# Attention with local blocks on one core: neighbouring ring slots share a score matmul, six buffers for the split and the turned probabilities, and half of the high-part casts on VectorE

## The chip, the cores and the metric

The kernel runs on one core of one Trainium2 chip. The metric is the device time of one execution in microseconds. A core has TensorE (PE in the rows; PEld is its weight load), VectorE (DVE), ScalarE (ACT), GpSimd (POOL) and SyncE (SP), which issues DMAs.

## The reference

Three layers run over x of shape 4 x 2048 x 256: a ternary feed-forward layer, attention, and the feed-forward layer again, each with a layernorm ahead and a residual. The change touches the attention alone:

```
q = einsum('bld,dhk->blhk', x, Wq) / sqrt(64)      # 16 heads of 64
k, v likewise;  g = sums of x over groups of 16 tokens
side_k, side_v = g @ Wk, g @ Wv                     # 128 side keys per batch
k_cat = [left block, own block, right block, side_k]   # 4 x 128 keys per block of 128 queries
logits = qb . k_cat + bias        # bias -1e9 where |distance| > 127 or outside the sequence
m = max(logits.max, 0);  p = exp(logits - m) / (sum exp(logits - m) + exp(-m))
y = p . v_cat;  out = y @ Wo
```

The first block of a batch has no left keys and the last one no right keys.

## The kernel before

The two feed-forward phases go over all tokens before and after the attention phase. The attention phase goes over 64 blocks of 128 queries, 16 for each of four batches, and in each over 16 heads. A pair of block and head is a **unit** u; its scores are 128 x 512 (128 x 384 in the first and last block of a batch). The keys and values of the last four blocks lie in a ring of four slots, and a fifth slot, SIDE, holds the side keys (`kr`, `vr`). Every f32 operand of a matmul is split into a high and a low f16 part, and a product is three matmuls: high times high, high times low, low times high.

The order of the work is written out by hand, one program per engine, each stepping over u; the offsets are `SCORE_AHEAD` 4, `EXP_AHEAD` 3, `SPLIT_AHEAD` 2, `TURN_AHEAD` 1 and `PV_LAG` 2. In its step u

- TensorE computes, at each fourth u, the scores of units u+4 to u+7, two heads at a time on the two halves of the array's rows (L1079, L1082); then pieces of the block's projections and turns, spread over the 16 steps by the table `PIECES`; then the values of unit u-2 (L1100);
- VectorE adds the mask and takes the maximum of unit u+4 (L1300, `largest`), then makes the low halves of the projections (L1292) and the smaller steps of layernorm and softmax;
- ScalarE casts the exponentials of unit u+2 to f16, the high half (L1254, `split_high`), takes the exponentials of unit u+3 (L1241), and evicts the high halves of the projections (L1213);
- GpSimd subtracts the high half of unit u+2 from the exponentials to get the low half (L978, `split_low`);
- SP turns both halves of unit u+1 by one DMA transpose (L947).

Scores and exponentials have four buffers each (`NBUF`), the split halves eight (`NPARTS`), the turned ones four. Work is held together by counting semaphores: `largest` of u+4 waits until `split_low` has read the buffer of u; a transpose of u waits for the low half and for the values of u-4. In `scores` (L1070 to L1076) neighbouring key tiles that lie in neighbouring ring slots are joined into one matmul; the tiles stand in the order left, side, own, right. Before the first unit, SP runs one transpose per split buffer, one after the other (L956).

Of the kernel before, what the change touches and what calls it, by code (L numbers as in the profile page):

```python
# [43 lines left out]
class Persistent:  # L44


    def __init__(self, nc, ctx):
# [13 lines left out]
        self.mask = sb("mask", [P, 4 * P], BF16)  # L61
# [14 lines left out]
def prepare(nc, w, x_in, wq, wk, wv, wo, w_up, w_down):  # L76
# [3 lines left out]
    with ExitStack() as ctx:  # L80
# [50 lines left out]
        def _(pool):  # L131
# [16 lines left out]
            for tile, sign in ((LEFT, -1), (RIGHT, 1)):  # L148
# [64 lines left out]
        def _(pe):  # L213
            pe.wait_ge(consts_ready, 5)
# [478 lines left out]
def attention_phase(nc, w):  # L693
# [27 lines left out]

    PIECES = [[(V1, 0)], [(V1, 1)], [(Q0, 0)], [(Q0, 1)], [(XTR, 0), (Q1, 0)], [(Q1, 1)], [(K0, 0)], [(K0, 1), (YT1, 0)],
# [25 lines left out]
    with ExitStack() as ctx:  # L748
# [21 lines left out]
        pt = [sb(f"probsT{n}", [P, 2 * 4, P], F16) for n in range(NBUF)]  # L770
# [5 lines left out]
        y = [sb(f"y{n}", [P, HD // 2], F32) for n in range(2)]  # L776
# [20 lines left out]
        phi_done = Events("phi_done")  # L797
        plo_done = Events("plo_done", NBUF)
        pv_done = Events("pv_done", NBUF + 1)
# [14 lines left out]
        class At:  # L814


            def __init__(self, b, i):
# [3 lines left out]
                self.eights = self.round * (U // NPARTS)  # L821
# [41 lines left out]
        class End(At):  # L863


            def __init__(self):
                self.first = self.last = False
                self.heads, self.halves, self.blocks = NBLK * H, NBLK * 2, NBLK
                self.eights = NBLK * H // NPARTS
# [53 lines left out]

        def columns(place):

            return slice(P if place == FIRST else 0, 3 * P if place == LAST else 4 * P)

        def tiles_of(at, v):

            j, place = v // H, place_of(at, v)  # L930
            tiles = [(LEFT, (j - 1) % RING), (SIDE_TILE, SIDE), (OWN, j % RING), (RIGHT, (j + 1) % RING)]
            return [(t, slot) for t, slot in tiles if (t, place) not in ((LEFT, FIRST), (RIGHT, LAST))]

        def turn_count(at, v):

            return (at.eights + v // NPARTS + 2) * 16

# [4 lines left out]
        def _(sp):  # L942
            def turn_probs(at, v):

                plo_done.wait(sp, at.heads + v)
                pv_done.wait(sp, at.heads + v - NBUF)
                sp.dma_start_transpose(pt[v % NBUF][:], parts_of[v % NPARTS][:].rearrange("p s n -> p (s n)")  # L947
                                       ).then_inc(turned[v % NPARTS], 16)
# [6 lines left out]
            for n in range(NPARTS):  # L955
                sp.dma_start_transpose(pt[n % NBUF][:], parts_of[n][:].rearrange("p s n -> p (s n)")).then_inc(turned[n], 16)  # L956
# [5 lines left out]
            for n in range(NPARTS):  # L962
                sp.wait_ge(turned[n], turn_count(end, n if n < TURN_AHEAD else n - NPARTS))
# [473 lines left out]
```

## Time and profile before

| what | value |
|---|---|
| median of 3 runs | 2376.45 us (2375.83 to 2380.56) |
| profiled execution | 2383.6 us |
| its span, from first to last instruction | 2381.9 us |
| mean granted TensorE clock | 0.982 of full speed; 1.00 in the attention stage |
| attention stage | about 444.8 to 2077.0 us |
| busy in the span: PE, DVE, ACT, POOL | 2133.8, 1889.1, 2158.8, 1641.8 us |

A row of the profile names a line of the kernel, an engine, an operation with its tiles, shapes and count, then busy time and mean duration. An instruction that overlaps the next one counts as busy in both, so the distance from start to start is the better measure of what it takes from its engine. "Idle before" is time in which the engine had nothing to do, with what ended it.

### The profile page before, as it was taken

Reading aid. Unit: us, or ns where it says so; the run is one execution under the profiler, and the core shown is the slowest. Engines: PE = TensorE matmul, PEld = TensorE weight load, DVE = VectorE, ACT = ScalarE, POOL = GpSimd, SP = SyncE. Lnnn points to the kernel's source line nnn. Section 1 sums busy time; section 2 is a strip of 40 time slices with the busy share of each in tenths; the row PEclk is TensorE's granted clock in tenths of the full one; section 3 lists DMA queues with packets and bytes.
Section 4 is the critical chain, followed back from the end, with each engine's and each line's share of the span. In section 5 each row is a group of like instructions: output and inputs, shape, how many; then the busy total and the mean of one; then the engine's idle time right before and its main releaser. Section 6 shows DMA issues by size and latency. Waiting matters only on the chain. (4 is left out here: it accounts for less than half of the span.)

```text
span 2381.9 us, 86866 instructions
## 1 busy us (share of the span) xinstructions
PE 2133.8 (90%) x34394; PEld 1692.7 (71%) x34394; DVE 1889.1 (79%) x4448; ACT 2158.8 (91%) x4422; POOL 1641.8 (69%) x1453
## 2 busy tenths in 40 slices
PE   1888885799999999999999999999999999979998
PEld 0555553578878777887877878787788788746666
DVE  6789996588888877887877888887787888768885
ACT  2988884599999999999999999999999999879997
POOL 0677775477777757777776777776677777656765
PEclk9999997899999999999999999999999999989999
DMA  5100000599999999999999999999999999901011
GB/s 187 60 0 0 0 0 1 93 168 171 166 170 167 169 164 162 170 172 163 170 170 164 168 174 169 171 168 169 164 169 169 171 168 170 162 10 36 26 35 36
DMA packets 1111260, 299.04 MB, mean 126 GB/s; under 512 B 1091440, under 2 KB 1109872, under 8 KB 1110896
## 3 DMA queue, kind: packets, MB, share of 16 engines
q1 hardware_dynamic: 1110896, 294.00, 80.0%
q8 instruction: 252, 4.13, 0.7%
q14 instruction: 112, 0.92, 0.1%
HBM read 14.68 MB, written 8.39 MB: 10 GB/s over the span
## 5 line engine op out<-in xcount | busy, mean ns | idle before, releaser
L978 POOL TENSOR_TENSOR probs_split<-probs,probs_split 128x512 f16<-128x512 f32 (+1 forms) x1026 | 1160.0, 1133 | 451.8 <-ACT probs_split L1254 451.8
L1300 DVE CUSTOM_DVE_ANT_0 probs<-score_ps,mask,neg_qk_scale 128x512 f32<-128x512 f32 (+1 forms) x1028 | 740.0, 720 | 140.7 <-PE score_ps L1082 138.3
L1241 ACT ACTIVATE probs<-probs,minus_max 128x512 f32<-128x512 f32 (+1 forms) x1027 | 715.6, 697 | 23.8 <-DVE minus_max L1300 22.9
L1254 ACT ACTIVATE probs_split<-probs 128x512 f16<-128x512 f32 (+1 forms) x1026 | 627.7, 612 | 14.2
L1100 PEld LDWEIGHTS y_ps<-v_parts,probsT 128*128 128x128 f16 x11922 | 456.4, 98 | 175.1 <-DMA probsT<-probs_split 108.6
L1100 PE MATMUL y_ps<-v_parts,probsT 128*128 128x64 f16 x11922 | 517.2, 193 | 66.6 <-DMA probsT<-probs_split 63.2
L1079 PE MATMUL score_ps<-k_parts,q_parts 64*128 64x128 f16 (+1 forms) x4524 | 380.0, 234 | 7.8 <-DVE minus_max L1300 5.4
L1082 PE MATMUL score_ps<-k_parts,q_parts 64*128 64x128 f16 (+1 forms) x4524 | 380.0, 234 | 0.0
L1079 PEld LDWEIGHTS score_ps<-k_parts,q_parts 64*128 64x128 f16 x4524 | 290.7, 94 | 50.0 <-DVE minus_max L1300 20.2
L1082 PEld LDWEIGHTS score_ps<-k_parts,q_parts 64*128 64x128 f16 x4524 | 290.7, 94 | 0.0
L1011 PE MATMUL item_ps<-b_xT,wk_split 128*128 128x128 f16 x3168 | 224.2, 222 | 18.1 <-DVE b_xT L1292 10.2
L1011 PE MATMUL item_ps<-b_xT,wq_split 128*128 128x128 f16 x3120 | 218.2, 220 | 0.1
L1011 PE MATMUL item_ps<-wo_split,yT_parts 128*128 128x256 f16 x1560 | 213.1, 273 | 3.9 <-DVE k_parts L1292 2.3
L1011 PE MATMUL item_ps<-wv_split,b_xT 128*128 128x512 f16 x786 | 212.5, 380 | 0.0
L1011 PEld LDWEIGHTS item_ps<-b_xT,wk_split 128*128 128x128 f16 x3168 | 184.5, 99 | 34.6 <-DVE b_xT L1292 14.1
L1241 ACT ACTIVATION_READ_ACCUMULATOR probs<-probs,minus_max 128x1 f32 x1027 | 194.1, 189 | 0.0
L384 POOL TENSOR_TENSOR hl_c<-h_c,hh_c 128x1024 f16<-128x1024 f32 x64 | 137.1, 2143 | 72.9 <-ACT hh_c L672 72.9
L1011 PEld LDWEIGHTS item_ps<-b_xT,wq_split 128*128 128x128 f16 x3120 | 178.6, 98 | 12.4 <-issue 10.1
L1011 PEld LDWEIGHTS item_ps<-wo_split,yT_parts 128*128 128x128 f16 x1560 | 134.1, 98 | 28.4 <-issue 10.1
L384 POOL TENSOR_TENSOR hl_a<-h_a,hh_a 128x1024 f16<-128x1024 f32 x64 | 136.9, 2149 | 22.3 <-ACT hh_a L672 22.3
L1292 DVE TENSOR_TENSOR q_parts<-item_ps,q_parts 128x512 f16<-128x512 f32 x130 | 89.8, 691 | 57.8 <-ACT q_parts L1213 57.6
L1292 DVE TENSOR_TENSOR v_parts<-item_ps,v_parts 128x512 f16<-128x512 f32 x140 | 96.5, 690 | 49.3 <-ACT v_parts L1213 48.7
(173 smaller groups left out, 4024.5 us busy)
## 6 DMA issues: line engine op xcount, KB each, us to landing
probsT<-probs_split SPq DMA_TRANSPOSE x1033, 4.1
out_x<-x_resident SPq DMA_DIRECT2D x16, 512.0 KB, 3.0
x_resident<-in_L_attn_x SPq DMA_DIRECT2D x14, 512.0 KB, 4.3
raw_up<-in_L_ffn_w_up SPq DMA_DIRECT2D x1, 1024.0 KB, 5.9
raw_down<-in_L_ffn_w_down SPq DMA_DIRECT2D x1, 1024.0 KB, 7.8
raw_q<-in_L_attn_Wq SPq DMA_DIRECT2D x1, 1024.0 KB, 9.7
raw_k<-in_L_attn_Wk SPq DMA_DIRECT2D x1, 1024.0 KB, 11.7
raw_v<-in_L_attn_Wv SPq DMA_DIRECT2D x1, 1024.0 KB, 13.5
```

What stands on the lines that cost most here:

```text
L384: nc.gpsimd.tensor_tensor(hs[LO][b][:, f], h[:, f], hs[HI][b][:, f], ALU.subtract).then_inc(hlo_ready, 1)
L978: nc.gpsimd.tensor_tensor(parts_of[v % NPARTS][:, LO, cols], probs[v % NBUF][:, cols], parts_of[v % NPARTS][:, HI, cols], ALU.subtract).th ...
L1011: last = nc.tensor.matmul(out, left(k, a), right(k, b), start=(k == 0 and m == 0), stop=(k == n - 1 and m == 2))
L1079: even = nc.tensor.matmul(score_ps[v % NBUF][:, t * P:(t + n) * P], qs[0:DH, j % 2, q_part, cols], kr[0:DH, slot:slot + n, k_part, cols], ...
L1082: odd = nc.tensor.matmul(score_ps[v % NBUF + 1][:, t * P:(t + n) * P], qs[DH:P, j % 2, q_part, cols], kr[DH:P, slot:slot + n, k_part, cols ...
L1100: last = nc.tensor.matmul(out, pt[v % NBUF][:, 4 * a + t, :], vr[:, slot, b, h * DH:(h + 1) * DH], start=(n == 0), stop=(n == len(passes) ...
L1241: nc.scalar.activation(probs[v % NBUF][:, cols], probs[v % NBUF][:, cols], ACT.Exp, bias=bias[:, j % 2, h:h + 1], scale=-1.0, accum_out=su ...
L1254: nc.scalar.activation(parts_of[v % NPARTS][:, HI, cols], probs[v % NBUF][:, cols], ACT.Copy).then_inc(phi_done.sem, 1)
L1292: nc.vector.tensor_tensor(dst, src, hi, ALU.subtract).then_inc(lo_done, 1)
L1300: nc.vector.tensor_tensor_reduce(out=probs[v % NBUF][:, cols], in0=score_ps[v % NBUF][:, cols], in1=w.mask[:, cols], scale=w.neg_qk_scale[ ...
```

## The change

- The tiles of a unit stand in an order that depends on its ring slot, so that more of them lie in neighbouring slots, and the mask holds the tiles for each of these orders. In the first and the last block of a batch the tile that is left out now always stands first.
- The split and the turned probabilities have six buffers each; in the first and the last block of a batch six tiles are turned in place of eight.
- Of every four units, the high half of the second and of the fourth is cast by VectorE, ahead of `largest` in the same step; ScalarE casts the other two.
- The values of a unit are computed three steps behind (`PV_LAG` 3), and y has one buffer in place of two.

```diff
-        self.mask = sb("mask", [P, 4 * P], BF16)
+        self.mask = sb("mask", [P, 8 * P], BF16)
...
-            for tile, sign in ((LEFT, -1), (RIGHT, 1)):
+            for tile, sign in ((0, -1), (2, 1), (4, 1), (5, -1)):
...
+    SIDE_LAST, RIGHT_FIRST, OWN_FIRST = ORDERS = ((LEFT, OWN, RIGHT, SIDE_TILE), (RIGHT, LEFT, OWN, SIDE_TILE),
+                                                  (OWN, RIGHT, LEFT, SIDE_TILE))
+    MASK_OF = {SIDE_LAST: 0, RIGHT_FIRST: 4, OWN_FIRST: 3}
...
-    SCORE_AHEAD, EXP_AHEAD, SPLIT_AHEAD, TURN_AHEAD, PV_LAG = 4, 3, 2, 1, 2
+    SCORE_AHEAD, EXP_AHEAD, SPLIT_AHEAD, TURN_AHEAD, PV_LAG = 4, 3, 2, 1, 3
     NBUF = 4
-    NPARTS = 8
+    NPARTS = 6
+    CAST_BY_DVE = (1, 3)
...
-        pt = [sb(f"probsT{n}", [P, 2 * 4, P], F16) for n in range(NBUF)]
+        pt = [sb(f"probsT{n}", [P, 2 * 4, P], F16) for n in range(NPARTS)]
...
+        def order_of(at, v):
+
+            place = place_of(at, v)
+            if place == INNER and (v // H) % RING == 0:
+                return OWN_FIRST
+            return RIGHT_FIRST if (v // H) % RING == RING - 1 and place != FIRST else SIDE_LAST
...
-                pv_done.wait(sp, at.heads + v - NBUF)
-                sp.dma_start_transpose(pt[v % NBUF][:], parts_of[v % NPARTS][:].rearrange("p s n -> p (s n)")
-                                       ).then_inc(turned[v % NPARTS], 16)
+                pv_done.wait(sp, at.heads + v - NPARTS)
+                sp.dma_start_transpose(pt[ring(at, v)][:, turned_tiles(at, v)], flat(at, v)).then_inc(turned[ring(at, v)], 16)
...
+            def split_high(at, v):
+
+                if v % 4 not in CAST_BY_DVE:
+                    return
+                cols = columns(place_of(at, v))
+                exp_done.wait(dve, at.heads + v)
+                dve.wait_ge(turned[ring(at, v)], turn_count(at, v - NPARTS))
+                nc.vector.tensor_copy(parts_of[ring(at, v)][:, HI, cols], probs[v % NBUF][:, cols]
+                                      ).then_inc(phi_done[v % 4], 1)
...
                 for u in range(U):
                     j, h = divmod(u, H)
+                    split_high(at, u + SPLIT_AHEAD)
                     largest(at, u + SCORE_AHEAD)
```

On VectorE, in an inner block around the steps 4 to 7, where the two Q evictions and the one of the turned x stand (q_parts, b_xT), these rows stood before; the "ISA" row with the mask is the maximum, the one behind it its read-out:

```order
L1300 ISA probs,minus_max<-score_ps,mask,neg_qk_scale 128x512
L1300 ISA minus_max 128x1
L1292 TENSOR_TENSOR q_parts<-item_ps,q_parts 128x512
L1300 ISA probs,minus_max<-score_ps,mask,neg_qk_scale 128x512
L1300 ISA minus_max 128x1
L1292 TENSOR_TENSOR b_xT<-y_ps,b_xT 128x2x128
L1300 ISA probs,minus_max<-score_ps,mask,neg_qk_scale 128x512
L1300 ISA minus_max 128x1
L1292 TENSOR_TENSOR q_parts<-item_ps,q_parts 128x512
```

And these stand there in the changed kernel:

```order
L1336 ISA probs,minus_max<-score_ps,mask,neg_qk_scale 128x512
L1336 ISA minus_max 128x1
L1328 TENSOR_TENSOR q_parts<-item_ps,q_parts 128x512
L1347 CAST probs_split<-probs 128x512
L1336 ISA probs,minus_max<-score_ps,mask,neg_qk_scale 128x512
L1336 ISA minus_max 128x1
L1328 TENSOR_TENSOR b_xT<-y_ps,b_xT 128x2x128
L1336 ISA probs,minus_max<-score_ps,mask,neg_qk_scale 128x512
L1336 ISA minus_max 128x1
L1328 TENSOR_TENSOR q_parts<-item_ps,q_parts 128x512
L1347 CAST probs_split<-probs 128x512
```

A cast has come in ahead of every second maximum. On ScalarE, at the same steps of an inner block, an exponential (L1241) was followed by a cast (L1254) in every step, with the evictions between them:

```order
L1213 ACTIVATE q_parts<-item_ps 128x512
L1254 ACTIVATE probs_split<-probs 128x512
L1241 ACTIVATE probs,prob_sums<-probs,minus_max 128x512
L1213 ACTIVATE b_xT<-y_ps 128x2x128
L1254 ACTIVATE probs_split<-probs 128x512
L1241 ACTIVATE probs,prob_sums<-probs,minus_max 128x512
L1213 ACTIVATE q_parts<-item_ps 128x512
```

Now the order there is:

```order
L1275 ACTIVATE probs,prob_sums<-probs,minus_max 128x512
L1247 ACTIVATE b_xT<-y_ps 128x2x128
L1290 ACTIVATE probs_split<-probs 128x512
L1275 ACTIVATE probs,prob_sums<-probs,minus_max 128x512
L1247 ACTIVATE q_parts<-item_ps 128x512
L1275 ACTIVATE probs,prob_sums<-probs,minus_max 128x512
```

Every second cast has gone from there.

## Rows read from the trace of the kernel before

**Rows 1.** Windows, twelve inner blocks: length, busy of PE, PEld, DVE, ACT, POOL

```profile
1316.80:1618.50 301.70, 290.72 (x5745) 244.67 (x5744) 248.65 (x626) 297.62 (x709) 228.68 (x204) 1.00 1.16 170
```

**Rows 2.** Waits in the same window: total us, times, longest

```profile
PEld y_ps L1100 <- DMA probsT<-probs_split: 13.6, 27, 1.4
DVE q_parts L1292 <- ACT q_parts L1213: 11.0, 21, 0.6
...
PEld score_ps L1079 <- DVE minus_max L1300: 5.6, 20, 0.5
...
PEld item_ps L1011 <- DVE b_xT L1292: 3.0, 7, 0.6
...
ACT probs L1241 <- DVE minus_max L1300: 0.5, 2, 0.3
```

**Rows 3.** Timeline of ScalarE in an inner block: start, duration in us

```profile
1008.07 0.71 ACT L1241 ACTIVATE probs<-probs,minus_max 128x512 f32<-128x512 f32 x1
...
1008.91 0.63 ACT L1254 ACTIVATE probs_split<-probs 128x512 f16<-128x512 f32 x1
1009.44 0.71 ACT L1241 ACTIVATE probs<-probs,minus_max 128x512 f32<-128x512 f32 x1
```

**Rows 4.** Timeline of TensorE's matmuls at 1003.9, 1370.8 and 1374.8 us

```profile
1003.85 0.27 PE L1079 MATMUL score_ps<-k_parts,q_parts 64*128 64x256 f16 x1
...
1003.96 0.27 PE L1079 MATMUL score_ps<-k_parts,q_parts 64*128 64x256 f16 x1
...
1004.16 0.84 PE L1011 MATMUL item_ps<-b_xT,wk_split 128*128 128x128 f16 x12
...
1370.81 0.64 PE L1044 MATMUL y_ps<-ident,y 128*128 128x128 f32 x4
1371.28 0.81 PE L1011 MATMUL item_ps<-wv_split,b_xT 128*128 128x512 f16 x3
...
1374.80 0.81 PE L1011 MATMUL item_ps<-wv_split,b_xT 128*128 128x512 f16 x3
1375.44 0.51 PE L1100 MATMUL y_ps<-v_parts,probsT 128*128 128x64 f16 x12
1375.79 0.83 PE L1011 MATMUL item_ps<-b_xT,wq_split 128*128 128x128 f16 x12
1376.46 0.51 PE L1100 MATMUL y_ps<-v_parts,probsT 128*128 128x64 f16 x12
```

**Rows 5.** Timeline of SP's queue at the start of the attention stage

```profile
427.95 24.85 SPq L956 DMA_TRANSPOSE probsT<-probs_split  x8
...
454.62 8.14 SPq L947 DMA_TRANSPOSE probsT<-probs_split  x6
```

**Rows 6.** DMA issues of the whole span: count, median us to landing

```profile
probsT<-probs_split SPq DMA_TRANSPOSE x1033, 4.1
```

**Rows 7.** Waits of SP's queue in the whole span

```profile
SPq L791 <- PE y_ps L1100: 55.7, 100, 2.2
```

**Rows 8.** Timeline of VectorE, two evictions back to back

```profile
1386.39 0.69 DVE L1292 TENSOR_TENSOR k_parts<-item_ps,k_parts 128x512 f16<-128x512 f32 x1
1387.00 0.68 DVE L1292 TENSOR_TENSOR yT_parts<-y_ps,yT_parts 128x512 f16<-128x512 f32 x1
```

**Rows 9.** Lines L1330 and L186: shortest/median/longest in ns

```profile
L1330 DVE TENSOR_SCALAR b_x_normed<-x_resident,b_mean_var,b_rstd x67: 412/1093/5272, 408.6 to 2076.7; 128x256 f32<-128x256 f32 x67
...
L186 DVE TENSOR_SCALAR positive<-raw_up,neg_thr x1: 1286/1286/1286, 13.5 to 13.5; 128x2048 f16<-128x2048 f32 x1
```

**Rows 10.** Timeline of VectorE and GpSimd at 1370 us

```profile
1370.00 1.22 DVE L1330 TENSOR_SCALAR b_x_normed<-x_resident,b_mean_var,b_rstd 128x256 f32<-128x256 f32 x1
...
1369.90 2.35 POOL L978 TENSOR_TENSOR probs_split<-probs,probs_split 128x512 f16<-128x512 f32 x2
```

**Rows 11.** Waits from 440 to 476 us, the first attention block

```profile
PE y_ps L1100 <- DMA probsT<-probs_split: 5.7, 3, 2.4
```

**Rows 12.** Waits of the whole span, preparation

```profile
POOL wmax_all L155 <- DVE wmax L192: 16.8, 1, 16.8
```

More of the change, by code:

```diff
@@ L775, in attention_phase @@
         rden = sb("inv_denominator", [P, H // 2], F32)
-        y = [sb(f"y{n}", [P, HD // 2], F32) for n in range(2)]
+        y = sb("y", [P, HD // 2], F32)
         yt = sb("yT_parts", [P, 2, NPAIR, P], F16)
@@ L796, in attention_phase @@
         exp_done = Events("exp_done")
-        phi_done = Events("phi_done")
+        phi_done = [sem(f"phi_done{n}") for n in range(4)]
         plo_done = Events("plo_done", NBUF)
-        pv_done = Events("pv_done", NBUF + 1)
+        pv_done = Events("pv_done", NPARTS + 1)
         turned = [sem(f"turned_back{n}") for n in range(NPARTS)]
@@ L922, in place_of, with low_columns, mask_of, flat @@
             return INNER
-        def columns(place):
-            return slice(P if place == FIRST else 0, 3 * P if place == LAST else 4 * P)
+        def order_of(at, v):
[3 more added lines that the diff above has]
+            return RIGHT_FIRST if (v // H) % RING == RING - 1 and place != FIRST else SIDE_LAST
+        def columns(place):
+            return slice(0 if place == INNER else P, 4 * P)
+        def low_columns(place):
+            return slice(0, 4 * P if place == INNER else 3 * P)
+        def mask_of(at, v):
+            cols = columns(place_of(at, v))
+            first = MASK_OF[order_of(at, v)] * P
+            return w.mask[:, first + cols.start:first + cols.stop]
         def tiles_of(at, v):
             j, place = v // H, place_of(at, v)
-            tiles = [(LEFT, (j - 1) % RING), (SIDE_TILE, SIDE), (OWN, j % RING), (RIGHT, (j + 1) % RING)]
-            return [(t, slot) for t, slot in tiles if (t, place) not in ((LEFT, FIRST), (RIGHT, LAST))]
+            slots = {LEFT: (j - 1) % RING, SIDE_TILE: SIDE, OWN: j % RING, RIGHT: (j + 1) % RING}
+            tiles = [(t, slots[key]) for t, key in enumerate(order_of(at, v))]
+            return tiles if place == INNER else tiles[1:]
+        def flat(at, v):
+            split = parts_of[ring(at, v)][:].rearrange("p s n -> p (s n)")
+            return split if place_of(at, v) == INNER else split[:, P:7 * P]
+        def turned_tiles(at, v):
+            return slice(0, 8) if place_of(at, v) == INNER else slice(1, 7)
         def turn_count(at, v):
-            return (at.eights + v // NPARTS + 2) * 16
+            return ((at.heads + v) // NPARTS + 2) * 16
+        def ring(at, v):
+            return (at.heads + v) % NPARTS
         def half(v):
@@ L961, in _ @@
             end = End()
-            for n in range(NPARTS):
-                sp.wait_ge(turned[n], turn_count(end, n if n < TURN_AHEAD else n - NPARTS))
+            for v in range(TURN_AHEAD - NPARTS, TURN_AHEAD):
+                sp.wait_ge(turned[ring(end, v)], turn_count(end, v))
         @block.gpsimd
@@ L1043, in turn_y @@
                 for r in range(4):
[L1044 removed]
+                    last = nc.tensor.transpose(bank[:, r * P:(r + 1) * P], y[:, r * P:(r + 1) * P], w.ident32[:])
                 last.then_inc(item_done, 1)
@@ L1174, in _ @@
             end = End()
+            values(end, -3)
             values(end, -2)
@@ L1390, in body @@
                     if h in (3, 11):
-                        normalise_y(at, u - 4, at.before(j))
+                        normalise_y(at, u - 4, at.before(j) if h == 3 else at.item(j, YT1) + 1)
                     for n, kind in due_late(at, u):
@@ L1399, in _ @@
                 largest(At(0, 0), v)
+            for v in range(SPLIT_AHEAD):
+                split_high(At(0, 0), v)
             batches(dve, body)
```

34 lines of the change are left out of this document (18 added, 16 removed).

## The prediction, made before the changed kernel was run

> **What bounds the kernel now.** I read five views in this order: the stretches, the waits of one quiet stretch, the timelines of ScalarE and TensorE there, the queue that issues the transposes, and the few VectorE instructions that meet GpSimd.
>
> The stretches first. The twelve inner blocks from 1316.8 to 1618.5 us take 301.7 us, 25.14 us a block of 16 heads ("units"). ScalarE is busy 297.6 us of it, 24.8 a block; VectorE 20.7, GpSimd 19.1, TensorE 24.2 [rows 1]. ScalarE hardly waits for anybody (0.5 us for the maxima), and the others wait for it: VectorE waits 11.0 us for the Q evictions alone [rows 2]. Its timeline shows why. An exponential that starts at 1008.07 is followed by its cast at 1008.91, 0.84 us later, and the cast by the next exponential 0.53 us later [rows 3]: of the 0.84 some 0.2 is the cast's wait for the exponential that has only just ended. 16 units of 1.37, with the nine evictions that partly fill those holes, make the 25 us. ScalarE is the bound.
>
> TensorE's 24.2 needs care, because a busy matmul includes its drain. From start to start, 12 value matmuls take 0.35 us (1375.44 to 1375.79), a V piece 0.64 (1374.80 to 1375.44), a Q or K piece of 12 matmuls 0.67 (1375.79 to 1376.46), four transposes 0.47 of their 0.64, and a score matmul of 256 columns 0.11 (1003.85 to 1003.96) [rows 4]. A block has 16 value groups (5.6), 4 V pieces (2.6), 8 Q and K pieces (5.4), 4 OUTP pieces of six matmuls of 256 columns (2.6), 10 transposes (1.1) and 8 score pairs of 12 x 128 columns, about 0.65 each (5.2): 22.5 us. The score matmuls use half-height weights; from the last of them to the next full-height one it is 0.20 us and not 0.11 (1003.96 to 1004.16) [rows 4], so a change of height costs 0.1; with eight changes in a block I add 0.8: **23.3 us** is TensorE's need. The rest to 25.14 is waiting, of which, as the weight loads see it, 13.6 us in twelve blocks are for transposed probabilities, 3.0 for turned x and 5.6 for scores' buffers [rows 2].
>
> The SP queue issues one transpose per unit. Six back to back take 8.14 us, about 1.37 each, so 16 take at least 22.0 us a block [rows 5].
>
> **The change, part by part.**
>
> *The casts.* Half of ScalarE's 16 casts a block go. Each leaves 0.53 us, and in a pair of units one of two waits of 0.2 as well: 24.8 - 8 x 0.53 = 20.6 or less. ScalarE stops being the bound.
>
> VectorE gets eight casts of 128x512, f32 to f16, both in SBUF. No row of before shows such a cast. Bounds: its evictions of the same size, from PSUM, take 0.69 us, 0.61 from start to start [rows 8]; below, the tensor_scalar of 256 columns inside SBUF takes 0.41 at its fastest, 0.32 without the overlap [rows 9]. The nearest row is the comparison of 2048 f32 columns into f16 inside SBUF at the kernel's start, 1.286 us, 0.63 ns a column where the eviction has 1.35 [rows 9]. From it and the 0.41, the slope is (1286 - 412) / 1792 = 0.49 ns a column, so 512 columns take 0.412 + 256 x 0.49 = 0.54 us; the tensor_scalar reads two scalars per partition, which a plain cast does not, so I go 0.05 below, to 0.49, and about 0.09 overlaps. I take **0.40 us** of VectorE's time; the ends are 0.32 and 0.61. VectorE then needs 20.7 + 8 x 0.40 = **23.9 us** a block, if the casts do not wait.
>
> *Whether they wait for GpSimd.* This decides the sign. The 256-column tensor_scalar that takes 0.41 at its fastest has a median of 1.09 [rows 9]: at 1370.00 it takes 1.22; the first of the two GpSimd subtractions that begin at 1369.90 ends about 1371.07, and the VectorE instruction 0.15 later [rows 10]. So a two-column VectorE instruction inside SBUF sits until the running GpSimd instruction ends. But the casts are not at random against GpSimd. GpSimd subtracts unit after unit; after a unit cast by VectorE it has that one and the next (cast by ScalarE, which now runs ahead) to do, 2.35 us for two [rows 10], and then stands idle, because its next subtraction needs VectorE's next cast. Between two casts VectorE has 20.7 / 8 = 2.6 us of other work on average, against 2.4 for GpSimd: the cast arrives, on average, at an idle GpSimd. In pairs with little other work (two maxima, one small item) it waits some 0.2, and a waiting instruction hides its own start-up. I put the net at zero. Behind the cast queue the maximum of u+4, and behind that TensorE's next score pair.
>
> The Trainium skill, page "SBUF — State Buffer", section "Who interferes with whom", says that of a VectorE instruction in a 2-port mode and a GpSimd one the second to issue is blocked until the first has finished; the row at 1370.00 agrees. What it would make of this change is a rival below.
>
> *Shared score matmuls.* Groups of adjoining slots per pair go from 2+3+3+4 to 2+2+1+2 over four slots. Columns stay. What a merge saves is the difference between two matmuls of 128 columns (2 x 0.67 / 12 = 0.112) and one of 256 (0.11) [rows 4]: 0 to 10 ns with the rows' rounding. Per block 8 pairs x 1.25 groups x 3 passes = 30 merges: 0 to 0.3 us. I take 0.1. The mask gets eight tiles instead of four and VectorE reads the same number of columns: nothing. Its longer set-up (a memset twice as wide, two more selects) lies in the preparation, where GpSimd afterwards waits 16.8 us for the weights' maxima [rows 12]; the cost is nothing there, and about 1 us, my estimate, without that cover.
>
> *Six buffers, lag of three, six-tile transposes.* Values of u are issued one unit later, 1.5 us, and a transpose waits for the values of u-6 instead of u-4 (SP waits 55.7 us in all there now [rows 7]). The casts by VectorE stand behind the other work of the unit before and come up to a unit later than ScalarE's, which uses up part of the lag; a transpose lands 4.1 us after issue [rows 6]. I take TensorE's waits for transposes down from 1.1 us a block (13.6 / 12) to 0.2. A cast waits for the transpose of the unit six before, not eight; that one is issued some four units, 6 us, ahead and lands in 4.1: nothing, and a unit's 1.5 us if it were later. At batch ends 130 units turn six tiles instead of eight; their issue takes between 6/8 of 1.37 us and all of it, which does not bound there: nothing. One y buffer: its writers already wait for items that end before; nothing.
>
> *The start.* Eight serial warm-up transposes, 24.85 us, become six, about 6 us less [rows 5]. TensorE waits 5.7 us for its first transposes there [rows 11], so between 0 and 5.7 are to be had; I take **5 us**.
>
> **Sum.** Per inner block TensorE needs 23.2, VectorE 23.9, SP 22.0, GpSimd 8 x (2.4 + 0.3) = 22, the 0.3 being a cast that waited. The longest is 23.9; with the waits that stay (turned x 3.0 / 12 = 0.25, score buffers up to 0.5, none of them all on VectorE) I take 24.0, which is 1.14 less than 25.14. 56 inner blocks: 64 us. The eight blocks beside batch ends have fewer columns and extra side items, and are not held by ScalarE alone: half of it, 5 us. Start: 5 us. Together 74 us. 2383.6 - 74 = 2309.6 for the profiled execution, which is 7 us above the median of the three runs: **2302 us**.
>
> **Rivals.**
> - *The casts meet GpSimd at random (slower).* GpSimd works 19.1 of 25.1 us; an instruction that arrives at random then waits 0.76 x 1.17 / 2 = 0.44 us. VectorE: 20.7 + 8 x 0.84 = 27.4 a block, 2.3 over today: 64 x 2.3 = +147, 2519 us. It decides from a mean wait of 0.15 us on (25.1 = 20.7 + 8 x 0.55). The median of 1.09 speaks for it, the chain through GpSimd against it. The rule of the Trainium skill's page named above leads here if the order of this kernel is left out of account.
> - *The cast runs at the evictions' pace (no change).* 20.7 + 8 x 0.61 = 25.6 a block on VectorE, of which a part is drain that overlaps: the bound changes hands, the time stays at 2370 to 2385. The 1.286 us row speaks against it.
> - *Several engines within 5% of each other (small gain).* With TensorE, VectorE, SP and GpSimd all at 22 to 24, uneven units cost more than 0.1: at 24.7 a block the gain is 0.4 x 64 + 5 = 31, 2345 us.
> - *VectorE's need is less (larger gain).* Part of 20.7 is drain that nothing waits for; if TensorE's 23.3 is reached everywhere, 1.8 x 64 + 5 = 120: 2256 us.
>
> **How the numbers follow.** A measurement here tells about 0.2% (5 us) from no change. Forecast (2270 to 2335): 0.52. Small gain (2335 to 2371): 0.17. Larger gain (below 2270): 0.15. No change: 0.05. Slower by the casts' waits: 0.11. So faster 0.84, same 0.05, slower 0.11. The range 2252 to 2362 holds the first three but for the ends, about 0.8; the forecast's own is 2270 to 2335.
>
> **What would show it.** In the changed profile: casts on VectorE of about 0.5 us when GpSimd is idle, and of at most 0.8 at the median; ScalarE busy near 20.5 a block with long waits for VectorE's maxima; VectorE near 95% busy; TensorE's waits for transposes mostly gone; score matmuls of 384 and 512 columns with unchanged time per column; a start some 5 us shorter. Wrong would make it: casts with a median above 1 us, GpSimd still above 75% busy and VectorE full; or transposes late again because SP's 1.37 us leave no room.

## The result, and the profile after

The changed kernel takes 2371.5 us (median of 10 runs, 2368.4 to 2373.8) against 2379.0 us before: a ratio of 0.997 [0.996, 0.998]. The forecast was 2302 us, range 2252 to 2362. The gain is 7.5 us where 74 were forecast. Two executions at a lower granted clock, one of casts_alone (2687.3 us, clock 0.752) and one of evict_even_one (2435.0 us, 0.845), are left out of the times below.

The same stretch of twelve inner blocks, cut at 25.35 us each, in the changed kernel, as in [rows 1] (columns: the stretch, its length, then the busy time of PE, PEld, DVE, ACT and POOL with their instructions, the granted clock, the DMA share and GB/s):

```profile
1310.00:1614.20 304.20, 287.07 (x5022) 227.68 (x5019) 282.55 (x722) 261.06 (x613) 224.60 (x206) 1.00 1.11 168
```

ScalarE went from 24.8 us busy a block to 261.1 / 12 = 21.8, VectorE from 20.7 to 23.5, TensorE from 24.2 to 23.9. No engine is full, and yet the block is 25.35 us long. 48 of the 56 inner blocks take 25.33 to 25.37 us, where those of before ranged from 24.95 to 27.2. Who waits for whom in that stretch (engine, tile and line, who was waited for, us in all, times, longest), beside [rows 2]:

```profile
POOL probs_split L1010 <- DVE probs_split L1347: 80.4, 97, 1.6
ACT probs L1275 <- DVE minus_max L1336: 41.0, 109, 0.7
...
PE score_ps L1111 <- DVE minus_max L1336: 12.6, 24, 0.6
DVE probs L1336 <- PE score_ps L1114: 10.7, 12, 0.9
...
DVE q_parts L1328 <- ACT q_parts L1247: 6.7, 24, 0.4
...
PE item_ps L1043 <- DVE b_xT L1328: 4.6, 12, 0.4
```

The transposes are gone from the list; the others wait for VectorE, and VectorE for TensorE and ScalarE. Two groups of its instructions (busy time in the stretch, mean duration in ns, idle time before them), the casts and the additions for the denominators:

```profile
L1347 DVE CAST probs_split<-probs 128x512 f16<-128x512 f32 x96 | 39.2, 408 | 0.0
L1385 DVE TENSOR_TENSOR denominator<-prob_sums,extra_logit 128x8 f32<-128x8 f32 x25 | 16.9, 675 | 0.0
```

The block can be read as eight pairs of units, from one VectorE cast to the next. These are all casts of one block (VectorE's timeline: start, duration, instruction), for the second pair everything that stands in it, and from the fifth the one long wait:

```profile
1330.65 0.41 DVE L1347 CAST probs_split<-probs 128x512 f16<-128x512 f32 x1
...
1333.70 0.42 DVE L1347 CAST probs_split<-probs 128x512 f16<-128x512 f32 x1
1334.04 0.74 DVE L1336 CUSTOM_DVE_ANT_0 probs<-score_ps,mask,neg_qk_scale 128x512 f32<-128x512 f32 x1
1334.71 0.08 DVE L1336 DVE_READ_ACCUMULATOR2_ANT minus_max<- 128x1 f32 x1
1334.71 0.68 DVE L1385 TENSOR_TENSOR denominator<-prob_sums,extra_logit 128x8 f32<-128x8 f32 x1
1335.31 0.74 DVE L1336 CUSTOM_DVE_ANT_0 probs<-score_ps,mask,neg_qk_scale 128x512 f32<-128x512 f32 x1
1335.98 0.08 DVE L1336 DVE_READ_ACCUMULATOR2_ANT minus_max<- 128x1 f32 x1
1336.15 0.69 DVE L1328 TENSOR_TENSOR v_parts<-item_ps,v_parts 128x512 f16<-128x512 f32 x1
1336.76 0.19 DVE L1389 RECIPROCAL inv_denominator<-denominator 128x8 f32<-128x8 f32 x1
1336.87 0.37 DVE L1347 CAST probs_split<-probs 128x512 f16<-128x512 f32 x1
...
1339.98 0.42 DVE L1347 CAST probs_split<-probs 128x512 f16<-128x512 f32 x1
...
1343.04 0.42 DVE L1347 CAST probs_split<-probs 128x512 f16<-128x512 f32 x1
...
1345.01 0.75 DVE L1336 CUSTOM_DVE_ANT_0 probs<-score_ps,mask,neg_qk_scale 128x512 f32<-128x512 f32 x1 [0.89 <-PE score_ps L1114]
...
1346.89 0.42 DVE L1347 CAST probs_split<-probs 128x512 f16<-128x512 f32 x1
...
1350.06 0.37 DVE L1347 CAST probs_split<-probs 128x512 f16<-128x512 f32 x1
...
1352.63 0.43 DVE L1347 CAST probs_split<-probs 128x512 f16<-128x512 f32 x1
...
1355.99 0.41 DVE L1347 CAST probs_split<-probs 128x512 f16<-128x512 f32 x1
```

ScalarE meanwhile (its timeline, from the same pair):

```profile
1334.82 0.72 ACT L1275 ACTIVATE probs<-probs,minus_max 128x512 f32<-128x512 f32 x1 [0.31 <-DVE minus_max L1336]
1335.45 0.19 ACT L1275 ACTIVATION_READ_ACCUMULATOR probs<-probs,minus_max 128x1 f32 x1
1335.54 0.58 ACT L1247 ACTIVATE v_parts<-item_ps 128x512 f16<-128x512 f32 x1
```

The pair closes on itself. The cast runs from 1333.70 to 1334.04 (0.34), the maximum to 1334.71 (0.67), ScalarE's exponential, for which that maximum is needed, begins 0.11 later and takes 0.72 with its read-out, the V eviction queued behind it 0.58, VectorE's low half begins 0.03 after it and takes 0.61, the reciprocal 0.11, and the next cast starts: 0.34 + 0.67 + 0.11 + 0.72 + 0.58 + 0.03 + 0.61 + 0.11 = 3.17 us, which is 1336.87 - 1333.70. VectorE's own work in that time is 0.17 us shorter, which it waits for the eviction. I call this chain the **round trip**. The pairs of a block are 3.05, 3.17, 3.11, 3.06, 3.85, 3.17, 2.57 and 3.36 us. Six of them hold an eviction of Q, K or V. In the last two VectorE works without such a wait. The one of 3.85 has VectorE's 0.89 us wait for scores, which hang on K, and so on the turned x.

### The profile page after: what moved, and what is told of

It reads as the page before. It is cut to its first block and busy times, and to the rows that moved or that the text cites. A ratio compares the mean times of both kernels' runs of the same rounds, so it can differ in the third digit from the quotient of the medians.

```text
span 2369.4 us, 79203 instructions
## 1 busy us (share of the span) xinstructions
PE 2114.0 (89%) x30563; PEld 1602.0 (68%) x30563; DVE 2073.0 (87%) x4961; ACT 1960.6 (83%) x3909; POOL 1619.5 (68%) x1453
## 5 line engine op out<-in xcount | busy, mean ns | idle before, releaser
L1010 POOL TENSOR_TENSOR probs_split<-probs,probs_split 128x512 f16<-128x512 f32 (+1 forms) x1026 | 1139.2, 1129 | 469.4 <-DVE probs_split L1347 444.9
L1275 ACT ACTIVATE probs<-probs,minus_max 128x512 f32<-128x512 f32 (+1 forms) x1027 | 724.8, 706 | 222.5 <-DVE minus_max L1336 220.9
L1133 PEld LDWEIGHTS y_ps<-v_parts,probsT 128*128 128x128 f16 x11931 | 469.2, 98 | 68.5 <-DVE v_parts L1328 0.6
L1111 PE MATMUL score_ps<-k_parts,q_parts 64*128 64x384 f16 (+3 forms) x2604 | 389.7, 286 | 66.0 <-DVE minus_max L1336 63.7
L1114 PE MATMUL score_ps<-k_parts,q_parts 64*128 64x384 f16 (+3 forms) x2604 | 389.7, 286 | 0.0
L1290 ACT ACTIVATE probs_split<-probs 128x512 f16<-128x512 f32 (+1 forms) x513 | 315.3, 615 | 12.9 <-DMA probsT<-probs_split 1.0
L1111 PEld LDWEIGHTS score_ps<-k_parts,q_parts 64*128 64x128 f16 x2604 | 192.1, 94 | 196.8 <-DVE minus_max L1336 122.2
L1043 PE MATMUL item_ps<-b_xT,wk_split 128*128 128x128 f16 x3168 | 222.1, 221 | 26.3 <-DVE b_xT L1328 23.6
L1347 DVE CAST probs_split<-probs 128x512 f16<-128x512 f32 (+1 forms) x513 | 206.5, 403 | 0.9 <-ACT probs L1275 0.9
L1114 PEld LDWEIGHTS score_ps<-k_parts,q_parts 64*128 64x128 f16 x2604 | 192.0, 94 | 0.0
L675 ACT ACTIVATE h_squared_c<-h_c 128x1024 f32<-128x1024 f32 x64 | 131.6, 2057 | 0.0
```

The lines of the kernel that those rows point to most:

```text
L675: nc.scalar.activation(hsq[:, :, both].rearrange("p n f -> p f n"), h[:, both], ACT.Square).then_inc(sq_done, 1)
L1010: nc.gpsimd.tensor_tensor(parts_of[ring(at, v)][:, LO, low_columns(place_of(at, v))], probs[v % NBUF][:, cols], parts_of[ring(at, v)][:, H ...
L1043: last = nc.tensor.matmul(out, left(k, a), right(k, b), start=(k == 0 and m == 0), stop=(k == n - 1 and m == 2))
L1111: even = nc.tensor.matmul(score_ps[v % NBUF][:, t * P:(t + n) * P], qs[0:DH, j % 2, q_part, cols], kr[0:DH, slot:slot + n, k_part, cols], ...
L1114: odd = nc.tensor.matmul(score_ps[v % NBUF + 1][:, t * P:(t + n) * P], qs[DH:P, j % 2, q_part, cols], kr[DH:P, slot:slot + n, k_part, cols ...
L1133: last = nc.tensor.matmul(out, pt[ring(at, v)][:, low * a + t, :], vr[:, slot, b, h * DH:(h + 1) * DH], start=(n == 0), stop=(n == len(pas ...
```

## The experiments

The inner block in this table is the median over the 56 inner blocks of the profiled run, from the first exponential of a block to that of the next. Ratios are to the kernel before, on the same chips; there its median was 2376.9 to 2383.0 us, so a few us between two rows can be the chip, and the ratios are the better comparison.

| run | median us | ratio | inner block us |
|---|---|---|---|
| before | 2379.0 | 1 | 25.18 (mean 25.34) |
| the change | 2371.5 | 0.997 [0.996, 0.998] | 25.35 |
| no_casts | 2343.0 | 0.985 [0.983, 0.987] | 24.96 |
| no_casts_lag2 | 2346.4 | 0.987 [0.984, 0.990] | 24.95 |
| casts_alone | 2399.2 | 1.008 [1.006, 1.010] | 25.46 |
| pairs_apart | 2375.7 | 0.999 [0.998, 1.000] | 25.36 |
| x_low_first | 2382.4 | 1.002 [1.001, 1.003] | 25.53 |
| x_early | 2370.4 | 0.994 [0.992, 0.997] | 25.35 |
| inside_ahead | 2377.4 | 1.000 [0.999, 1.002] | 25.50 |
| cast_one | 2338.4 | 0.981 [0.979, 0.983] | 24.70 |
| evict_first | 2331.1 | 0.978 [0.976, 0.980] | 24.59 |
| none_evict | 2402.9 | 1.011 [1.007, 1.014] | 26.00 |
| one_evict_x | 2327.6 | 0.976 [0.973, 0.979] | 24.52 |
| evict_inside | 2326.2 | 0.978 [0.975, 0.982] | 24.56 |
| evict_even | 2325.1 | 0.977 [0.974, 0.979] | 24.52 |
| evict_even_in | 2321.4 | 0.975 [0.973, 0.978] | 24.61 |
| evict_even_one | 2325.9 | 0.977 [0.974, 0.980] | 24.70 |

### The casts and the rest, apart

My first theory was a ring through TensorE's second score pair (theory A below); the first four runs test it and separate the casts from the rest.

```diff
-    CAST_BY_DVE = (1, 3)
+    CAST_BY_DVE = ()
```

> The whole change but for the casts, all of which stay on ScalarE. Theory A: ScalarE is the bound again, inner block 25.1 to 25.4 us as in the kernel before, with the 7 us of the shorter start gained: 2366 to 2376 us, so the casts moved the time by nothing. Rival D, the casts do bring the 64 us and the rest of the change costs as much: 2420 us or more. Rival E, the rest of the change brings a gain that the casts take away: below 2360 us.

Measured 2343.0 us: rival E. The casts cost 2371.5 - 2343.0 = 28.5 us, and the rest of the change gains 2379.0 - 2343.0 = 36 us. Over the same length of time as above, ScalarE (the fourth busy time) is full in this run, 301.5 of 304.2 us:

```profile
1310.00:1614.20 304.20, 291.85 (x5082) 231.81 (x5080) 253.90 (x638) 301.48 (x721) 232.81 (x210) 1.00 1.11 171
```

The other side, the casts put into the kernel before:

```diff
+    CAST_BY_DVE = (1, 3)
...
-        phi_done = Events("phi_done")
+        phi_done = [sem(f"phi_done{n}") for n in range(4)]
...
+                    split_high(at, u + SPLIT_AHEAD)
                     largest(at, u + SCORE_AHEAD)
```

> The kernel before with the casts of every second unit on VectorE and nothing else of the change: eight split and four turned buffers, values two steps behind, tiles in the old order. Theory A: the ring of waits closes here as well, and the waits for transposes, which the longer lag removes, are in it too: inner block 25.3 to 26 us, no gain at the start, 2376 to 2420 us. Rival D, the casts bring 64 us and something else in the change eats it: 2310 to 2330 us.

Measured 2399.2 us, 20 us slower than before, inside what A said and far from D. The four kernels fit together: without casts on VectorE the undisturbed inner blocks (the length that comes up most often) take 24.95 us with the old buffers and with the new, with casts some 25.35 with both; the rest of the change takes away what lies above (mean 25.34 to 24.96, and 25.60 to 25.32).

Which part of the rest does it, the lag or something else? On top of no_casts, the values two steps behind again:

```diff
-    SCORE_AHEAD, EXP_AHEAD, SPLIT_AHEAD, TURN_AHEAD, PV_LAG = 4, 3, 2, 1, 3
+    SCORE_AHEAD, EXP_AHEAD, SPLIT_AHEAD, TURN_AHEAD, PV_LAG = 4, 3, 2, 1, 2
...
-            values(end, -3)
```

> All casts on ScalarE, six split and six turned buffers, merged score matmuls, but the values two steps behind, not three. The same with three steps took 2343 us, the kernel before 2379 us, of which 7 us lie in the start. If the longer lag is what takes the waits for transposes out: blocks of 25.0 to 26 us again and 2365 to 2375 us. If the buffers do it, so that a transpose no longer waits for the values four units before: 2340 to 2348 us.

Measured 2346.4 us: not the lag, so the six turned buffers with what else is left of the rest; no run takes these apart. TensorE waits 16.9 us for transposes in the whole of this run, where it waits for none in no_casts, and still the inner block stays at 24.95 us, so waits of this size cost nothing there.

### What holds the block at 25.35 us

```diff
-                    if u % NBUF == 0:
-                        for pair in range(0, NBUF, 2):
-                            scores(at, u + SCORE_AHEAD + pair)
+                    if u % 2 == 0:
+                        scores(at, u + SCORE_AHEAD)
```

> The second pair of scores of each four units is issued two steps later; all else is as in the changed kernel (inner block 25.35 us, 2371.5 us). Theory A, a ring of waits: in the changed kernel the maximum of step 3 lets TensorE begin the second score pair of step 4, and TensorE's work from there to the first score pair of step 8 lets VectorE begin the maximum of step 8; 17.5 us of VectorE and 7.85 us of TensorE stand in one line. With the pairs apart that line is cut, TensorE needs 22.6 us plus eight more changes of height at 0.1, so 23.4, VectorE 23.2: inner block 23.4 to 24.2 us, 2270 to 2310 us. Rival B, VectorE is full with the casts: the block stays at 25.35 us or above, 2368 to 2380 us. Rival C, the wait for turned x alone holds TensorE: the block falls by less than 0.3 us.

The inner block stays at 25.36 us. TensorE's 12.6 us of waiting for maxima at the score pairs are gone, and the time is not shorter: theory A, with the score pairs in the ring, falls. Rival B stands so far. The other run against A:

```diff
+                    if h == XTR_SLOT + 1:
+                        for n, kind in due(at, u):
+                            item(at, n, kind)
                     largest(at, u + SCORE_AHEAD)
-                    for n, kind in due(at, u):
+                    for n, kind in due(at, u) if h != XTR_SLOT + 1 else ():
                         item(at, n, kind)
```

> In step 5 VectorE makes the low half of the turned x between the cast and the maximum, not behind the maximum. Theory A, a ring of waits: TensorE's 0.54 us wait ahead of the K pieces goes or falls to 0.2, and since it lies in the ring the block falls by 0.3 to 0.54 us to 24.8 to 25.05: 2337 to 2352 us. Rival B, VectorE is full: only the order changes, 2368 to 2375 us.

Neither: the block grew to 25.53 us. VectorE's wait for the scores and TensorE's for the turned x are gone from the list; in their place, against 6.7 us for Q before the edit, there stand in twelve blocks of this run:

```profile
DVE q_parts L1328 <- ACT q_parts L1247: 10.6, 24, 0.7
...
DVE k_parts L1328 <- ACT k_parts L1247: 7.6, 12, 0.6
```

That gave theory F, the round trip of the pair: the low half of x (0.34 us) now stands ahead of the maximum that lets the exponential begin, so the fourth pair grew from 3.06 to 3.43 us, while the fifth fell from 3.85 to 3.66, as VectorE's casts of this run show:

```profile
1345.99 0.42 DVE L1347 CAST probs_split<-probs 128x512 f16<-128x512 f32 x1
...
1349.42 0.42 DVE L1347 CAST probs_split<-probs 128x512 f16<-128x512 f32 x1
...
1353.08 0.41 DVE L1347 CAST probs_split<-probs 128x512 f16<-128x512 f32 x1
```

0.37 - 0.19 = 0.18, which is 25.53 - 25.35. The runs that follow test F.

```diff
                     split_high(at, u + SPLIT_AHEAD)
-                    exponentials(at, u + EXP_AHEAD)
                     for n, kind in due(at, u):
                         item(at, n, kind)
+                    exponentials(at, u + EXP_AHEAD)
```

> On ScalarE the evictions of a step stand ahead of its exponential, not behind it; all else is as in the changed kernel (inner block 25.35 us, 2371.5 us). Theory F, round trips: the block is VectorE's own work, 23.2 us, plus what it waits in two round trips that both pass through a ScalarE eviction queued behind an exponential: maximum, exponential, eviction, low half (0.2 to 0.7 us each, several a block), and y, turned x, its eviction, its low half, K, scores, maximum (0.9 us a block). Taking the exponential out of both shortens the block to 23.6 to 24.9 us: 2260 to 2343 us. Rival B, VectorE is full with the casts: 25.3 us, 2368 to 2375 us. Rival G, the later exponential makes the casts wait instead: 25.4 us or more, 2375 us or more.

Measured 2331.1 us, inside F's range; the undisturbed block is 24.50 us. VectorE has the same instructions in the same order, so rival B is out: it was not full.

```diff
+                    if h == XTR_SLOT:
+                        block_item(at, b, j, XTR, (0,))
                     for kind, piece in PIECES[h]:
                         if kind not in TURNS:
                             block_item(at, b, j, kind, (piece,))
-                    if h == XTR_SLOT:
-                        block_item(at, b, j, XTR, (0,))
```

> On TensorE x is turned at the start of step 4, ahead of the first piece of the second Q half, not behind it, 0.67 us earlier in the round trip y, turned x, K, scores, maximum. Theory F: that round trip is shorter by 0.2 to 0.67 us, but the shorter one through the exponentials takes over, as it did with the x low half first (25.53 us): 25.0 to 25.5 us, 2349 to 2382 us, and VectorE's wait of 0.89 us for the scores in step 8 falls while its waits for ScalarE's evictions rise. Rival H, the trip through x alone sets the time: 24.7 to 24.8 us, 2330 to 2337 us.

The block is 25.35 us to the hundredth and VectorE's wait for scores 10.7 us in twelve blocks, as without the edit. H is out. F's time holds, but its second trip was wrong in its first half: the turned x is evicted behind an exponential whether TensorE turns it early or late, so that trip too goes by way of the maximum and the exponential, not by way of y.

```diff
+                    if h in (1, 9):
+                        denominators(at, u - 2)
+                    if h == NORM_SLOT + 1:
+                        normalise_x(at.blocks + j + 3, at.item(j, XTR) + 1)
                     split_high(at, u + SPLIT_AHEAD)
                     largest(at, u + SCORE_AHEAD)
```

(The same two calls are taken out further down in the step.)

> VectorE's three instructions that read two operands inside SBUF while GpSimd works (two additions for the denominators, 0.60 us from start to start, and the normalisation of x, 0.95) are moved to the front of the next cast, where GpSimd is idle; all else is as in the changed kernel (25.35 us, 2371.5 us). Theory F: these three lie in VectorE's part of the round trip, and fall to about 0.33 and 0.33 to 0.40 us: 2 x 0.27 + 0.55 = 1.1 us a block less, 24.2 to 24.6 us, 2300 to 2325 us. Rival K, they lie in stretches where VectorE waits afterwards anyway: 25.2 to 25.35 us, 2362 to 2372 us. Rival L, the instructions were slow by themselves, not by GpSimd: durations unchanged.

The times missed both F and K: 2377.4 us, the block 0.15 us longer. The additions themselves fell from 675 to 156 ns, so L is out (the normalisation stayed at 1.0 us; GpSimd is in the next subtraction there too). VectorE's group of additions in twelve blocks, and the pair that was shown above, now without the addition between the two maxima:

```profile
L1385 DVE TENSOR_TENSOR denominator<-prob_sums,extra_logit 128x8 f32<-128x8 f32 x24 | 3.8, 156 | 0.0
```

```profile
1336.51 0.16 DVE L1385 TENSOR_TENSOR denominator<-prob_sums,extra_logit 128x8 f32<-128x8 f32 x1
1336.59 0.42 DVE L1347 CAST probs_split<-probs 128x512 f16<-128x512 f32 x1
...
1337.59 0.75 DVE L1336 CUSTOM_DVE_ANT_0 probs<-score_ps,mask,neg_qk_scale 128x512 f32<-128x512 f32 x1
...
1339.04 0.69 DVE L1328 TENSOR_TENSOR v_parts<-item_ps,v_parts 128x512 f16<-128x512 f32 x1 [0.69 <-ACT v_parts L1247]
...
1339.76 0.38 DVE L1347 CAST probs_split<-probs 128x512 f16<-128x512 f32 x1
```

From cast to cast it is 3.17 us again. The 0.6 us that VectorE saved between the two maxima came back as a longer wait for the same eviction, 0.69 in place of 0.17, and the additions, now ahead of two casts and 0.074 us long from start to start, put 2 x 0.074 us into the trip: 25.35 + 0.15 = 25.50, the block of this run. My expectation had taken them for part of the trip where they stood; they were beside it. This is the round trip at its plainest: VectorE's own work fell by a microsecond a block and the block became longer.

```diff
-    CAST_BY_DVE = (1, 3)
+    CAST_BY_DVE = (3,)
```

> VectorE casts every fourth unit in place of every second. Theory F: VectorE has 4 x 0.33 = 1.3 us less of its own work a block and fewer waits for GpSimd, and ScalarE with four casts more needs about 23 us, below both bounds: 24.0 to 24.6 us, 2285 to 2324 us. Rival I, each cast on VectorE costs by itself, so the time lies on the line between no casts (2343 us) and the changed kernel (2371.5 us): 2352 to 2362 us. Rival J, ScalarE is still the bound: 24.9 us, 2340 to 2345 us.

Measured 2338.4 us and 24.70 us: none of the three. Half of the casts leave the trip and the gain is larger than I's line, but Q's low halves (9.2 us in twelve blocks) and the maxima (18.0 us, for scores) still wait, and the block did not reach F's 24.0 to 24.6.

On top of the evictions ahead of the exponential, all casts back on ScalarE:

```diff
-    CAST_BY_DVE = (1, 3)
+    CAST_BY_DVE = ()
...
                     split_high(at, u + SPLIT_AHEAD)
-                    exponentials(at, u + EXP_AHEAD)
                     for n, kind in due(at, u):
                         item(at, n, kind)
+                    exponentials(at, u + EXP_AHEAD)
```

> Evictions ahead of the exponential with all casts on ScalarE. Theory F: ScalarE is the bound, the order changes only which hole an eviction fills: 24.95 us or up to 1.5 us more, 2343 to 2440 us, so that the evictions' order is worth something only with casts on VectorE, and the casts are then worth 12 us or more. Rival N, the order is a gain by itself: 2331 us or below.

Measured 2402.9 us, as F said. That order by itself costs ScalarE some 60 us (2402.9 against 2343.0): in its timeline every cast starts some 0.83 us after its exponential and the evictions come behind the cast, while in no_casts an eviction often stands between the two and fills that time. With that order the casts on VectorE are worth some 72 us (2402.9 - 2331.1). Against the best kernel with all casts on ScalarE, no_casts, they are worth some 12 us.

### What is left

The edits of cast_one, evict_first and x_early together:

```diff
-    CAST_BY_DVE = (1, 3)
+    CAST_BY_DVE = (3,)
...
+                    if h == XTR_SLOT:
+                        block_item(at, b, j, XTR, (0,))
                     for kind, piece in PIECES[h]:
...
-                    exponentials(at, u + EXP_AHEAD)
                     for n, kind in due(at, u):
                         item(at, n, kind)
+                    exponentials(at, u + EXP_AHEAD)
```

> The three edits together: every fourth cast on VectorE, evictions ahead of the exponential on ScalarE, x turned at the start of step 4. Theory F: what is left is the longest engine, TensorE at 22.6 to 23.3 us and ScalarE near 23: 23.3 to 24.2 us, 2240 to 2298 us. Rival I, casts cost by themselves: 2340 us or more.

Measured 2327.6 us: a smaller gain than F said, a larger one than rival I allows.

The edits of evict_first and inside_ahead together:

```diff
-                    exponentials(at, u + EXP_AHEAD)
                     for n, kind in due(at, u):
                         item(at, n, kind)
+                    exponentials(at, u + EXP_AHEAD)
...
+                    if h in (1, 9):
+                        denominators(at, u - 2)
...
                     split_high(at, u + SPLIT_AHEAD)
```

> The edit before this one together with the evictions ahead of the exponential on ScalarE (2331 us, shortest block 24.50 us). Theory F: both shorten the same line of work, VectorE's own 22.1 us and TensorE's 22.6 to 23.3 us are the bounds: 23.4 to 24.0 us, 2265 to 2305 us. Rival M, transposes come late again, since SP takes 1.37 us for each and the block nears 22 us: no further gain, 2320 to 2335 us.

Measured 2326.2 us: the time of rival M. In evict_first, ScalarE waited with exponentials behind it for TensorE's turns, in twelve blocks:

```profile
ACT yT_parts L1247 <- PE y_ps L1076: 12.6, 12, 1.3
...
ACT b_xT L1247 <- PE y_ps L1069: 10.7, 13, 1.1
...
DVE q_parts L1328 <- ACT q_parts L1247: 4.6, 13, 0.6
```

so the next runs leave those two evictions where they were:

```diff
-                    for n, kind in due(at, u):
+                    for n, kind in due(at, u) if u % 2 == 0 else ():
                         item(at, n, kind)
                     exponentials(at, u + EXP_AHEAD)
+                    for n, kind in due(at, u) if u % 2 else ():
+                        item(at, n, kind)
```

> On ScalarE the evictions of the even steps (Q, K and V) stand ahead of the exponential, those of the odd steps (turned x, first half of the turned y) stay behind it. With all evictions ahead it took 2331 us and ScalarE waited there 0.8 and 1.0 us a block for TensorE's turns, which held up exponentials. Theory F: only the evictions of Q, K and V stand in the round trip maximum, exponential, eviction, low half, cast, so all of its gain stays and the new waits go: inner blocks of 23.6 to 24.4 us, 2275 to 2325 us. Rival O, the remaining 24.5 us are the engines' own work: 2328 to 2336 us. Rival P, the gain came from the turned x and y: 2350 to 2372 us.

Measured 2325.1 us, the undisturbed block 24.50 us again. P is out: all of the gain lies in the evictions of Q, K and V. The two waits are all but gone, but the block is no shorter, so F's 23.6 to 24.4 missed; what VectorE still waits for is TensorE's scores, 16.4 us in twelve blocks. With the additions and the normalisation of x moved as well:

```diff
+                    for n, kind in due(at, u) if u % 2 == 0 else ():
+                        item(at, n, kind)
                     exponentials(at, u + EXP_AHEAD)
...
+                    if h in (1, 9):
+                        denominators(at, u - 2)
...
                     split_high(at, u + SPLIT_AHEAD)
```

> The same with the denominators' additions moved to the front of the next cast. Theory F: with the round trip cut, VectorE's own work counts, and 2 x 0.53 us less of it shorten the block: 23.2 to 24.0 us, 2260 to 2305 us. Rival M, late transposes bound it: 2320 to 2330 us.

Measured 2321.4 us, the shortest time of this study, 2.5% below the kernel before. Its undisturbed blocks are 24.08 us, 0.42 shorter, but 37 of the 56 inner blocks take 24.3 to 26 us. In twelve blocks of it:

```profile
DVE probs L1338 <- PE score_ps L1114: 19.9, 22, 1.7
...
ACT probs_split L1290 <- DMA probsT<-probs_split: 13.7, 21, 1.9
...
PE y_ps L1133 <- DMA probsT<-probs_split: 9.1, 17, 1.2
```

The transposes are late again, for TensorE's values and for ScalarE's casts, which wait for the split buffer of six units before. That is rival M. F's range missed. M is not the whole of it: VectorE's casts, 408 ns in the changed kernel, now take 484 in the mean (468 in evict_inside), since 26 of the 94 take longer than 0.45 us, most of them some 0.67; all 26 begin inside a GpSimd subtraction and end 0.28 us behind it. That is the rival of casts that meet GpSimd, come back in a shorter block: it eats 6.3 us in twelve blocks, half of what the moved additions save.

```profile
L1349 DVE CAST probs_split<-probs 128x512 f16<-128x512 f32 x94 | 45.5, 484 | 0.6 <-ACT probs L1275 0.5
```

That kernel with every fourth cast on VectorE:

```diff
-    CAST_BY_DVE = (1, 3)
+    CAST_BY_DVE = (3,)
```

> The same again with every fourth cast on VectorE, not every second. Theory F: ScalarE gets four casts of 0.53 us or more and the wait of each for its exponential, about 23.5 us, VectorE loses 1.3 us: 23.5 to 24.4 us, 2270 to 2325 us. Rival M, late transposes bound it: 2320 to 2330 us.

Measured 2325.9 us: the time of M again. What keeps evict_even's undisturbed block at 24.50 us, and why transposes come late at 24.1 when 16 x 1.37 = 22.0 us of issue [rows 5] would still fit, was not settled.

## Why the prediction was wrong

- **The casts' own cost: right.** 0.40 us was taken with ends at 0.32 and 0.61; a cast takes 408 ns, and 0.33 from start to start, as 1333.70 to 1334.04.
- **The casts meet an idle GpSimd: right.** They have no idle time before them in the stretch, 84 of the 96 begin with GpSimd idle, none takes longer than 0.45 us, and GpSimd waits 80.4 us for them. The rival with random meetings is out for this kernel. Its mechanism did strike another instruction, which I had not priced: the denominators' addition, 404 ns before in the mean, is now always issued while GpSimd works and takes 675.
- **ScalarE stops being the bound: right.** 21.8 us a block busy where I said 20.5, with 41 us of waiting for maxima in twelve blocks.
- **VectorE needs 23.9 us: about right.** 25.35 less its waits (10.7 + 6.7 + 2.3 + 1.3 us in twelve blocks, and small ones) is some 23.6.
- **Merged scores and lag: priced at next to nothing, and nothing here contradicts it.** A score matmul of 256 columns takes 270 ns before and after, and one of 512 columns 379; no run has the merges alone. The lag gave 3 us (2346.4 against 2343.0), which the intervals do not tell from none.
- **The start: 7.0 us** (the first block 23.21 us, before 30.17) where I took 5, and 5.7 was my upper bound.
- **The step that failed: "The longest is 23.9; with the waits that stay (turned x 3.0 / 12 = 0.25, score buffers up to 0.5, none of them all on VectorE) I take 24.0."** That leaves VectorE 0.1 us of waiting a block; it waits 1.75, and 23.6 + 1.75 make the 25.35. The waits in that sum were TensorE's. VectorE's own, 11.0 us for the Q evictions [rows 2], I had read as the mark of a full ScalarE and let go with it. ScalarE was full there, as no_casts confirms. But where half of the casts leave it, the waits stay for another reason, the order: ScalarE evicts behind an exponential that needs VectorE's latest maximum, and VectorE needs the eviction before it goes on. That trip is as long on an idle ScalarE, and the change put a cast of 0.33 us into it. So the inner blocks gave 56 x 0.02 = 1 us in place of 64. That the trip sets the time is shown by evict_first, inside_ahead and x_low_first.
- **A second step failed the other way.** "ScalarE is the bound" made the transposes' waits worth nothing by themselves, so that the rest of the change was priced at the 5 us of the start. It gains 36 (no_casts). The mean inner block falls from 25.34 to 24.96, (25.34 - 24.96) x 56 = 21 us, which the quiet twelve blocks of [rows 1], at 25.14, half hid; the first block gives 7.0, and the other blocks beside batch ends some 9, for which I had nothing from this part. Late transposes are the likely cause in the inner blocks: before, TensorE waits for them in the whole span as the row below shows, and the longer an inner block, the more of this it holds; in no_casts it does not wait for them at all.

```profile
PE y_ps L1100 <- DMA probsT<-probs_split: 63.2, 112, 2.4
```

So -74 us was forecast, -69 from the casts and -5 from the rest; the rest gave -36 and the casts +28.5, together -7.5.

The rival "the cast runs at the evictions' pace (no change)" had the time, 2370 to 2385 us, but by luck: a cast takes 0.33 us from start to start and not 0.61, and the time stayed because a gain and a loss nearly cancelled. "Several engines within 5% of each other" (2345 us) is out by its reason, uneven units: 48 of the 56 blocks lie within 25.33 to 25.37 us. Most of the signs that I had named for the forecast came true (short casts, a ScalarE that waits for maxima, VectorE 93% busy, no waits for transposes, a shorter start), and the time did not follow: none of them asked what VectorE waits for.

## What to carry to other kernels

The longest engine's need is a bound and not a forecast where two in-order engines hand each other work several times per unit: add up one turn of the trip between them from the timeline (maximum, exponential, eviction, low half, cast), and see whether it repeats with the period. If it does, an instruction moved into the trip costs its full time though its engine has room, and one taken out beside the trip saves nothing. A wait that looks like a full engine may be such a queue position; a change of the order on the engine waited for, here the evictions ahead of the exponential on ScalarE, tells the two apart and gave some 40 us without touching any instruction.

## What the runs showed of the hardware

The denominators' addition of 128x8 with both operands in SBUF takes 675 ns in the mean when GpSimd is in a subtraction, and 156 when it is idle, 0.07 us from start to start. In the stretch of the changed kernel each of them begins inside a GpSimd subtraction and ends 0.02 us behind it. The Trainium skill, page "SBUF — State Buffer", section "Who interferes with whom", says that a VectorE instruction with two SBUF inputs contends with a GpSimd instruction that reads SBUF; these rows agree.

A cast of 128x512 from f32 to f16 inside SBUF takes VectorE 408 ns in the mean in the changed kernel, where most meet GpSimd idle, and mostly some 0.67 us in evict_even_in when it begins inside a subtraction.
